# Five early expert tiles chosen on GpSimd and loaded by SyncE, two reorderings, and dummy products on TensorE

## The chip, the core and the metric

One core of a Trainium2 chip runs the whole kernel. The metric is the device time of one launch in microseconds, taken as the median of several executions. TensorE (PE) multiplies matrices, VectorE (DVE) and ScalarE (ACT) do elementwise work, GpSimd (POOL) does small elementwise work and the DMAs whose rows are chosen by an index, and SyncE (SP) issues plain DMAs. The five run their own instruction streams, each in its own order, and wait for one another through semaphores.

## What is computed

A gated cross-attention block followed by a mixture of experts, for 2048 tokens of 256 channels:

```
x = x + tanh(g_xattn) * attention(layernorm(x), ctx)          # 8 heads of 64, 1601 keys and a null key
x = x + tanh(g_ffn)   * experts(layernorm(x))
experts: e = argmax(softmax((x @ w_red) @ wg_n.T));  score = max(softmax(...))
         out = (gelu(x @ W1[e] + b1[e]) @ W2[e] + b2[e]) * score   # 8 experts, 256 -> 512 -> 256
```

Each token goes to one expert only. The kernel gathers the tokens of each expert into tiles of 128 rows, so that it multiplies each token by the weights of its own expert alone.

## The kernel before

**Attention.** The keys and queries are projected and normalised first (about the first 100 us). Then four blocks of 512 queries (`NQB = 4`) run through 52 steps each (4 pairs of heads times 13 tiles of keys): TensorE forms scores, ScalarE takes exponentials (L604), TensorE multiplies by the values (L838), and VectorE adds the exponentials up (L1231, `psum_added`) for the denominators. While one block is in attention, the block before it is finished, normalised and routed: VectorE works out each token's row in a DRAM table, `tokens_by_expert` (in the code `rows_dram`), which has a region for each expert, and GpSimd scatters the rows with four indirect DMAs (L537, `scattered`). The scatter of the third block ends just before the attention of the last block does.

**Early tiles.** When three of four blocks are scattered, some tiles of 128 rows are already full. The kernel picks `FIRST = 5` of them (`first_tiles`, L1383 to L1403) from the row counters `next_row`: the expert of each (`owner`), its first row (`tile_row`), and where the late tiles begin (`region_late`). In the kernel before, VectorE does this as 15 instructions right after its last add of attention; the instruction that writes `tile_row` raises `first_tiles_ready`. ScalarE waits for that, issues the five loads of the tiles into `xs[0..4]` (L701 to L703), and only then copies the weights of the first expert (`take_w1`, L671 to L675, each two copies at L674).

**An expert tile.** For tile j: TensorE turns the tile (`turn_xs`, L1006), VectorE or ScalarE copies it out (`copy_xsT`), TensorE forms the hidden layer (`hidden`, 16 products at L1016), ScalarE takes four gelus (`gelus`, L687), TensorE forms the output (`output`, 8 products at L1025), VectorE adds bias, gate and residual (`finish`, L1416 and L1419), and GpSimd scatters the result (`send`, L544). `output(j)` waits for `finish(j - 2)`, whose bank in PSUM it reuses.

**Between attention and the late tiles** (about 496 us to 548 us) the order is written by hand on each engine. VectorE, after `first_tiles`, inverts the last denominators (L1428), multiplies (L1430), takes statistics of the projected rows, normalises, and hands them on; TensorE projects the rows (L1000) as soon as `attnT` is there and goes on with the early tiles, with the turning of the last block (`turn_x2`), its gate logits (`logits`, L878) and its ranks (`ranks`, L886 to L887) in between. VectorE's `choose` and `place` turn those into rows, GpSimd scatters the last block (`scattered` reaches 16 tiles), and VectorE works out the 18 late tiles (L1460 to L1486, `tiles_ready`). Only then does VectorE do `finish(2)`, `finish(3)` and `finish(4)` (L1487). SyncE waits for `tiles_ready` and for the scatter and loads tile 5 (L414), the first of the late ones, which then run in a loop over six buffers to the end.

**Other things that the change touches.** SyncE issues the last two pieces of W2 and then the bias `b2bc` (L404, `in_b2`; VectorE waits for it before `finish(0)`). ScalarE's order for the early tiles stands at L704 to L721; among it is `scale_x1` (L618), which writes half of the normalised rows of the last block (`xn2_ready`), and `keep_x2T`. `keep_warm` (L734) issues products of the identity with some data into a place that nobody reads; before, it is called once, near the start. On GpSimd and VectorE, `link` lets an instruction raise a semaphore and makes the engine wait for it, so that the next one sees its result.

Of the kernel before, what the change touches and what calls it, by code (L numbers as in the profile page):

```python
# [7 lines left out]
ALU = mybir.AluOpType  # L8
# [8 lines left out]
P = 128  # L17
# [13 lines left out]
def flamingo_block(nc, x, ctx_768, mask, g_xattn, g_ffn, g_norm, Wq, Wkv, null_kv, q_scale, k_scale,  # L31
# [37 lines left out]
    with ExitStack() as ctx:  # L69
        def sb(name, shape, dt=F32):  # L70
            return ctx.enter_context(nc.sbuf_tensor(name, shape, dt))
# [146 lines left out]
        def by_expert(name):  # L218
# [17 lines left out]
        full_tiles, full_scan, full_start, full_end, region_late, to_next = (  # L236
            sb(f"{n}", [P, E]) for n in ("full_tiles", "full_scan", "full_start", "full_end", "region_late", "to_next"))
        passed, passed_rows = (sb(n, [P, FIRST, E]) for n in ("passed", "passed_rows"))
        first_owner, first_row = (sb(n, [P, FIRST]) for n in ("first_owner", "first_row"))
# [107 lines left out]
        def _(sp):  # L347
# [22 lines left out]
            def load_w2(c):  # L370
                sp.dma_start(w2[c].rearrange("p (e n) -> p e n", e=E),
                             W2[:, c * P:(c + 1) * P, :].rearrange("e p n -> p e n")).then_inc(in_w2, 16)
# [29 lines left out]
            for c in range(2, HC):  # L402
                load_w2(c)
            sp.dma_start(b2bc, b2.rearrange("e c -> (e c)").rearrange("(a n) -> a n", a=1).to_broadcast([P, E * C])  # L404
# [22 lines left out]
        def _(pool):  # L427
# [17 lines left out]
            def later_constants():  # L445
                pool.memset(ones[:, :], 1.0)
                pool.memset(before[:, :], 1.0)
                pool.memset(null_col[:, :], 0.0)
                pool.memset(empty_rows[:, :], 0.0)
# [64 lines left out]

            for it in range(NQB):
# [20 lines left out]
                for j in range(TQ):  # L536
                    pool.indirect_dma_start(rows_dram, bass.IndirectOffsetOnAxis(of_tiles(slot_i, it * TQ + j, 1), 0),  # L537
                                            of_tile(rows, it, j), None, bounds_check=E * REGION - 1
                                            ).then_inc(scattered, 16)

# [11 lines left out]
        def _(act):  # L552
# [146 lines left out]
            act.wait_ge(scattered, 16 * TQ * (NQB - 1))  # L699
            act.wait_ge(den_ready, NQB * PAIRS + 2)  # L700
            for j in range(FIRST):  # L701
                r = act.value_load(tile_row[0:1, j:j + 1], min_val=0, max_val=E * REGION)
                act.dma_start(xs[j], rows_dram[bass.ds(r, P), :]).then_inc(xs_in[j], 16)  # L703
# [9 lines left out]
            copy_xsT(3, 3)  # L713
            scale_x1(NQB - 1, range(2))
            gelus(2, 2)
            keep_x2T(NQB - 1, 0)
            take_w1(4, 4)
# [14 lines left out]
        def _(pe):  # L732
# [318 lines left out]
            output(4, 4)  # L1051

# [8 lines left out]
            pe.wait_ge(tiles_ready, 1)  # L1061
            turn_xs(FIRST, FIRST, 0)
# [9 lines left out]
        def _(dve):  # L1072
# [310 lines left out]
            def first_tiles():  # L1383
                link(dve.tensor_tensor(full_cmp[:, :, :], next_row[:, :].unsqueeze(2).to_broadcast([P, E, FULL_BEFORE]),
                                       full_edges[:, :, :], ALU.is_gt))
                link(dve.tensor_reduce(full_tiles[:, :], full_cmp[:, :, :], AX.X, ALU.add))
                link(dve.tensor_tensor_scan(full_scan[:, :], ones[:, 0:E], full_tiles[:, :], 0.0, ALU.mult, ALU.add))
                link(dve.tensor_tensor(full_start[:, :], full_scan[:, :], full_tiles[:, :], ALU.subtract))
                dve.tensor_scalar(full_end[:, :], full_scan[:, :], float(FIRST), None, ALU.min)
                link(dve.tensor_scalar(full_start[:, :], full_start[:, :], float(FIRST), None, ALU.min))  # L1390
                dve.tensor_tensor(passed[:, :, :], full_end[:, :].unsqueeze(1).to_broadcast([P, FIRST, E]),
                                  slot_tile_no[:, 0:FIRST].unsqueeze(2).to_broadcast([P, FIRST, E]), ALU.is_le)
                link(dve.tensor_tensor(full_tiles[:, :], full_end[:, :], full_start[:, :], ALU.subtract))
                link(dve.tensor_scalar(to_next[:, :], full_tiles[:, :], -float(P), float(REGION), ALU.mult, ALU.add))
                dve.tensor_reduce(first_owner[:, :], passed[:, :, :], AX.X, ALU.add)
                link(dve.tensor_tensor(passed_rows[:, :, :], passed[:, :, :],
                                       to_next[:, :].unsqueeze(1).to_broadcast([P, FIRST, E]), ALU.mult))
                link(dve.tensor_reduce(first_row[:, :], passed_rows[:, :, :], AX.X, ALU.add))
                dve.tensor_copy(owner[:, 0:FIRST], first_owner[:, :])
                dve.scalar_tensor_tensor(tile_row[:, 0:FIRST], slot_tile_no[:, 0:FIRST], float(P), first_row[:, :],  # L1400
                                         ALU.mult, ALU.add).then_inc(first_tiles_ready, 1)
                dve.scalar_tensor_tensor(region_late[:, :], full_tiles[:, :], float(P), region_row[:, :],
                                         ALU.mult, ALU.add)  # L1403

            first_tiles()

# [14 lines left out]

            last_block = NQB - 1
# [33 lines left out]
            choose(last_block)  # L1456
            place(last_block)
# [29 lines left out]
            for j in range(2, FIRST):  # L1487
                finish(j, j)
# [40 lines left out]
```

## Time and profile before

| | us |
|---|---|
| median of 3 runs | 627.73 |
| lowest and highest | 627.72, 628.21 |
| the profiled execution | 629.1 |
| its span, first to last instruction | 627.2 |
| mean granted TensorE clock | 0.983 of full |

The profiled execution is 1.9 us longer than its own span, and 1.4 us longer than the median. Times in the rows below are microseconds from the start of the span. A row of the timeline has the start, the duration, the engine, the line of the code, the operation, what it writes and reads, how many instructions are merged into the row, and in brackets how long the engine stood idle before it and what released it.

### The profile page before, as it was taken

The numbers are of one execution on the slowest core, as the hardware profiler recorded it, in microseconds if no ns is written. First come the engines' busy times: TensorE is split into PE (matmuls) and PEld (weight loads), VectorE is DVE, ScalarE is ACT, GpSimd is POOL, SyncE is SP. The second block draws the span as 40 slices with busy tenths as digits, with TensorE's granted clock in tenths as the row PEclk, the third lists the DMA queues.
The fourth block names the chain that finished last, engine by engine and source line by source line (L and its number), as shares of the span: only waits on it lengthen the run. The fifth ranks groups of instructions, "written<-read, shape, count | busy, mean of one in ns | idle before, by whom it ended". The sixth has DMA issues, their size and how long they took to land.

```text
span 627.2 us, 10368 instructions
## 1 busy us (share of the span) xinstructions
PE 587.5 (94%) x3348; PEld 277.8 (44%) x3349; DVE 459.8 (73%) x714; ACT 360.5 (57%) x482; POOL 156.0 (25%) x189
## 2 busy tenths in 40 slices
PE   6899998999999999999999999999999969499995
PEld 3344553333332522342443243252234358299995
DVE  2797996878888689869868888968996982513332
ACT  1345766666766477756556766647775336245661
POOL 1766874000000061103016102006210210502222
PEclk9999999999999999999999999999999989779999
DMA  8800999999300000005000002200000730423320
GB/s 261 284 2 6 360 376 376 376 375 376 113 1 18 18 1 18 13 7 217 1 17 17 0 17 81 70 0 0 0 0 0 253 100 2 145 75 93 95 77 23
DMA packets 37785, 66.82 MB, mean 107 GB/s; under 512 B 3093, under 2 KB 11510, under 8 KB 37624
## 3 DMA queue, kind: packets, MB, share of 16 engines
q1 hardware_dynamic: 32990, 57.76, 26.8%
q0 software_dynamic: 2384, 6.31, 2.7%
q10 hardware_dynamic: 2378, 2.34, 1.4%
q8 instruction: 17, 0.28, 0.2%
q14 instruction: 16, 0.13, 0.1%
HBM read 20.89 MB, written 43.28 MB: 102 GB/s over the span
## 4 chain that ended last, share of the span: by engine, by line
PE 69%; DVE 14%; POOL 6%; issue 6%; ACT 3%; ACTq 1%; DMA 1%; DVEq 0%; POOLq 0%
PE bank L838 22%; PE pairbank L824 17%; PE bank L1016 7%; PE pairbank L1025 6%; PE bank L856 3%; DVE region L1231 3%; DVE region L1236 3%; POOL region L522 3%; PE pairbank L782 2%; PE pairbank L783 2%; POOL rows L525 2%; ACT region L604 2%; PE bank L795 1%; PE bank L849 1%; PE bank L878 1%
## 5 line engine op out<-in xcount | busy, mean ns | idle before, releaser
L604 ACT ACTIVATE region<-pairbank,key_bias,sim_scale 128x1024 f32<-128x1024 f32 (+1 forms) x208 | 241.7, 1202 | 139.3 <-PE pairbank L824 123.4
L1231 DVE TENSOR_TENSOR region<-region 128x1024 f32<-128x1024 f32 (+1 forms) x176 | 219.9, 1249 | 34.2 <-ACT region L604 28.1
L838 PE MATMUL bank<-region,v 128*64 128x512 f32 (+1 forms) x832 | 201.9, 605 | 1.5 <-ACT region L604 1.4
L824 PE MATMUL pairbank<-q_now,kT 64*128 64x512 f16 (+1 forms) x1248 | 154.8, 378 | 4.8 <-ACT region L604 4.5
L824 PEld LDWEIGHTS pairbank<-q_now,kT 64*128 64x128 f16 (+1 forms) x1248 | 51.9, 95 | 126.6 <-ACT region L604 60.4
L838 PEld LDWEIGHTS bank<-region,v 128*64 128x64 f32 (+1 forms) x832 | 50.3, 136 | 105.0 <-issue 99.6
L1016 PE MATMUL bank<-region 128*128 128x128 f32 x368 | 50.2, 295 | 7.1 <-ACT region L674 3.6
L518 POOL TENSOR_TENSOR st_w<-st_w,minus_half 128x4 f32<-128x4 f32 x4 | 4.1, 1035 | 205.5 <-DVE st_w L1271 205.5
L1016 PEld LDWEIGHTS bank<-region 128*128 128x128 f32 x368 | 48.9, 209 | 9.3 <-ACT region L674 5.8
L1236 DVE RECIPROCAL region<-bank 128x512 f32<-128x512 f32 x15 | 50.2, 3350 | 0.0
L499 POOL TENSOR_TENSOR inv_norm<-norm_sq,minus_half 128x8 f32<-128x8 f32 x29 | 48.6, 1676 | 2.5 <-POOL norm_sq L496 0.2
L687 ACT ACTIVATE region<-bank,b1t 128x128 f32<-128x128 f32 x92 | 26.2, 371 | 38.4 <-PE bank L1016 38.4
L537 POOL DMA_INDIRECT tokens_by_expert<-rows,slot_i x16 | 17.5, 1093 | 104.4 <-DVE rows L1331 70.5
L544 POOL DMA_INDIRECT out<-region x23 | 22.4, 974 | 60.1 <-DVE region L1419 59.5
L1416 DVE TENSOR_TENSOR region<-pairbank,kT 128x256 f32<-128x256 f32 x23 | 9.8, 425 | 35.5 <-PE pairbank L1025 34.7
L767 PE MATMUL pairbank<-region 128*128 128x512 f32 x52 | 25.9, 622 | 2.7 <-DVE region L1164 2.7
L1228 DVE TENSOR_TENSOR region<-region 128x1024 f32<-128x1024 f32 x16 | 19.5, 1221 | 9.1 <-ACT region L604 6.7
L1410 DVE COPY region<-bank 128x256 f32<-128x256 f32 x18 | 7.6, 424 | 24.8 <-PE bank L1006 24.8
L674 ACT ACTIVATE region<-w_first 128x512 f32 x23 | 14.6, 634 | 18.3 <-issue 13.2
L581 ACT ACTIVATE region<-pairbank 128x512 f32<-128x512 f32 x29 | 17.2, 595 | 12.9 <-PE pairbank L783 12.9
L1025 PE MATMUL pairbank<-kT,region 128*128 x92 | 24.5, 390 | 0.0
L580 ACT ACTIVATE v<-pairbank 128x512 f32<-128x512 f32 x13 | 7.8, 598 | 28.3 <-PE pairbank L770 24.5
(227 smaller groups left out, 620.6 us busy)
## 6 DMA issues: line engine op xcount, KB each, us to landing
tokens_by_expert<-empty_rows SPq DMA_DIRECT2D x8, 4369.0 KB, 33.8
region<-tokens_by_expert SPq DMA_DIRECT2D x18, 257.0 KB, 2.8
q_now<-q_later SPq DMA_DIRECT2D x12, 256.0 KB, 2.2
rows<-in_x SPq DMA_DIRECT2D x4, 512.0 KB, 10.2
w_first<-in_L_ffn_W SPq DMA_DIRECT2D x1, 2048.0 KB, 15.3
q_later<-in_L_ffn_W SPq DMA_DIRECT2D x1, 2048.0 KB, 7.6
kT<-in_L_ffn_W SPq DMA_DIRECT2D x2, 1024.0 KB, 7.2
region<-tokens_by_expert ACTq DMA_DIRECT2D x5, 257.0 KB, 3.2
```

Source lines behind the costliest of these rows:

```text
L499: pool.tensor_tensor(inv_norm[b][:, :], norm_sq[b][:, :], minus_half[:, 0:H], ALU.pow).then_inc(scale_ready, 1)
L544: pool.indirect_dma_start(out_rows, bass.IndirectOffsetOnAxis(xs[b][:, ROW - 1:ROW].bitcast(U32), 0), fin[b], None, bounds_check=N - 1, oo ...
L604: act.activation(probs[k % NP][0:r, :], pairbank[k % 2][0:r, :], ACT.Exp, bias=key_bias[0:r, kt:kt + 1], scale=sim_scale[0:r, :]).then_inc ...
L687: act.activation(hT[b % 2][:, m * P:(m + 1) * P], hidden_bank(b)[:, m * P:(m + 1) * P], ACT.Gelu, bias=b1t[:, bass.ds(e * HC + m, 1)]).the ...
L767: pe.matmul(out, chunk1T[b], wkv1[:, half * INNER:(half + 1) * INNER], start=True, stop=False)
L824: last = pe.matmul(pairbank[k % 2][0:r, i * QB:(i + 1) * QB], kT[channels, pair, of_key, kt * P:kt * P + r], q_now[channels, 2 * pair + of ...
L838: last = pe.matmul(bank[pair % 2][i * D:(i + 1) * D, :], v[0:r, kt, h * D:(h + 1) * D], probs[k % NP][0:r, i * QB:(i + 1) * QB], start=(kt ...
L1016: last = pe.matmul(hidden_bank(b)[:, m * P:(m + 1) * P], w1_now[b % 2][:, c, m * P:(m + 1) * P], xsT[b % 2][:, c * P:(c + 1) * P], start=( ...
L1025: last = pe.matmul(output_bank(b), hT[b % 2][:, m * P:(m + 1) * P], w2[m][:, bass.ds(e * C, C)], start=(m == 0), stop=(m == HC - 1))
L1228: dve.tensor_tensor(acc, probs[(k - 1) % NP], probs[k % NP], ALU.add).then_inc(psum_added, 2)
L1231: dve.tensor_tensor(acc[0:r, :], acc[0:r, :], probs[k % NP][0:r, :], ALU.add).then_inc(psum_added, 1)
L1236: dve.reciprocal(rden, bank[2][:, :]).then_inc(rden_ready, 1)
```

## The change

GpSimd chooses the five early tiles, in 29 small instructions placed after it has issued the scatter of the third block; VectorE's 15 instructions go, and VectorE waits for `first_tiles_ready` instead, ahead of its last denominators. SyncE issues the five loads instead of ScalarE, between the last pieces of W2 and the bias. `finish(2)` moves from behind `tiles_ready` to between `choose` and `place`. ScalarE does `gelus(2)` ahead of `scale_x1` and `take_w1(4)` ahead of `keep_x2T`. TensorE gets four dummy products after `output(4)` and five more after its wait for `tiles_ready`.

```diff
             for c in range(2, HC):
                 load_w2(c)
+
+            sp.wait_ge(first_tiles_ready, 1)
+            sp.wait_ge(scattered, 16 * TQ * (NQB - 1))
+            sp.wait_ge(pv_done, NQB * STEPS + NP)
+            sp.wait_ge(psum_added, NQB * STEPS + NP)
+            for j in range(FIRST):
+                r = sp.value_load(tile_row[0:1, j:j + 1], min_val=0, max_val=E * REGION)
+                if j == FIRST - 1:
+                    sp.wait_ge(den_ready, NQB * PAIRS + 2)
+                sp.dma_start(xs[j], rows_dram[bass.ds(r, P), :]).then_inc(xs_in[j], 16)
             sp.dma_start(b2bc, b2.rearrange("e c -> (e c)").rearrange("(a n) -> a n", a=1).to_broadcast([P, E * C])
...
+            def added(dst, a, b):
+                link(pool.tensor_tensor(dst, a, b, ALU.add))
+
+            def sum_of_experts(of):
+                added(of[:, :, 0:4], of[:, :, 0:4], of[:, :, 4:8])
+                added(of[:, :, 0:2], of[:, :, 0:2], of[:, :, 2:4])
+                added(of[:, :, 0:1], of[:, :, 0:1], of[:, :, 1:2])
+
+            def first_tiles():
+
+                link(pool.tensor_tensor(full_cmp[:, :, :], next_row[:, :].unsqueeze(2).to_broadcast([P, E, FULL_BEFORE]),
+                                        full_edges[:, :, :], ALU.subtract))
+                link(pool.tensor_scalar(full_cmp[:, :, :], full_cmp[:, :, :], 0.0, None, ALU.is_gt))
+                added(full_cmp[:, :, 0:6], full_cmp[:, :, 0:6], full_cmp[:, :, 6:12])
+                added(full_cmp[:, :, 0:3], full_cmp[:, :, 0:3], full_cmp[:, :, 3:6])
+                added(full_cmp[:, :, 0:1], full_cmp[:, :, 0:1], full_cmp[:, :, 1:2])
+                added(sums[:, 0, PAD:PAD + E], full_cmp[:, :, 0], full_cmp[:, :, 2])
+                for i in range(3):
+                    added(sums[:, i + 1, PAD:PAD + E], sums[:, i, PAD:PAD + E],
+                          sums[:, i, PAD - (1 << i):PAD - (1 << i) + E])
+                scan = sums[:, 3, PAD:PAD + E]
+                link(pool.tensor_tensor(full_start[:, :], scan, sums[:, 0, PAD:PAD + E], ALU.subtract))
+                link(pool.tensor_scalar(full_start[:, :], full_start[:, :], float(FIRST), None, ALU.min))
+                link(pool.tensor_scalar(full_end[:, :], scan, float(FIRST), None, ALU.min))
+                link(pool.tensor_tensor(full_start[:, :], full_end[:, :], full_start[:, :], ALU.subtract))
+                link(pool.tensor_tensor(passed[:, :, :], full_end[:, :].unsqueeze(1).to_broadcast([P, FIRST, E]),
+                                        slot_tile_no[:, 0:FIRST].unsqueeze(2).to_broadcast([P, FIRST, E]), ALU.subtract))
+                pool.tensor_scalar(passed[:, :, :], passed[:, :, :], 0.0, None, ALU.is_le)
+                link(pool.tensor_scalar(to_next[:, :], full_start[:, :], -float(P), float(REGION), ALU.mult, ALU.add))
+                link(pool.tensor_tensor(passed_rows[:, :, :], passed[:, :, :],
+                                        to_next[:, :].unsqueeze(1).to_broadcast([P, FIRST, E]), ALU.mult))
+                sum_of_experts(passed_rows)
+                sum_of_experts(passed)
+                link(pool.tensor_scalar(full_end[:, 0:FIRST], slot_tile_no[:, 0:FIRST], float(P), None, ALU.mult))
+                pool.tensor_copy(owner[:, 0:FIRST], passed[:, :, 0])
+                link(pool.tensor_tensor(full_end[:, 0:FIRST], full_end[:, 0:FIRST], passed_rows[:, :, 0], ALU.add))
+                pool.tensor_copy(tile_row[:, 0:FIRST], full_end[:, 0:FIRST])
+                link(pool.tensor_scalar(full_start[:, :], full_start[:, :], float(P), None, ALU.mult))
+                pool.tensor_tensor(region_late[:, :], full_start[:, :], region_row[:, :], ALU.add
+                                   ).then_inc(first_tiles_ready, 1)
...
+                if it == NQB - 2:
+                    first_tiles()
...
             act.wait_ge(first_tiles_ready, 1)
-            act.wait_ge(scattered, 16 * TQ * (NQB - 1))
-            act.wait_ge(den_ready, NQB * PAIRS + 2)
-            for j in range(FIRST):
-                r = act.value_load(tile_row[0:1, j:j + 1], min_val=0, max_val=E * REGION)
-                act.dma_start(xs[j], rows_dram[bass.ds(r, P), :]).then_inc(xs_in[j], 16)
             take_w1(0, 0)
...
             copy_xsT(3, 3)
+            gelus(2, 2)
             scale_x1(NQB - 1, range(2))
-            gelus(2, 2)
+            take_w1(4, 4)
             keep_x2T(NQB - 1, 0)
-            take_w1(4, 4)
...
             output(4, 4)
+            both_pairs = wo[:, 0:2, :].rearrange("p r n -> p (r n)")
+            keep_warm(4, both_pairs, pairbank[1][:, 0:INNER])
...
             pe.wait_ge(tiles_ready, 1)
+            keep_warm(5, both_pairs, pairbank[1][:, 0:INNER])
             turn_xs(FIRST, FIRST, 0)
...
-            first_tiles()
...
+            dve.wait_ge(first_tiles_ready, 1)
             last_block = NQB - 1
...
             choose(last_block)
+            finish(2, 2)
             place(last_block)
...
-            for j in range(2, FIRST):
+            for j in range(3, FIRST):
                 finish(j, j)
```

The diff also drops the small tiles that VectorE no longer writes, adds `sums` (with a GpSimd memset of 48 columns near the start) and an assertion on the sizes.

## Rows read from the trace of the kernel before

**Rows 1.** Busy time by stretch; per engine busy us, granted clock, DMA share, GB/s.
```profile
540.00:550.00 10.00, 5.54 (x15) 3.94 (x16) 3.15 (x7) 2.19 (x4) 5.84 (x6) 0.54 0.63 201
```
**Rows 2.** The chain that ended last: start, duration, engine, tile, line.
```profile
510.44 3.46 PE bank L1016 x16
...
548.90 3.77 PE bank L1016 x16
```
**Rows 3.** Timeline, 490 to 502 us, GpSimd and VectorE.
```profile
490.74 0.97 POOL L537 DMA_INDIRECT tokens_by_expert<-rows,slot_i  x1 [0.30 <-issue]
490.80 7.86 DVE L1231 TENSOR_TENSOR region<-region 128x1024 f32<-128x1024 f32 x6
...
498.58 0.25 DVE L1384 TENSOR_TENSOR full_cmp<-next_row,full_edges 128x96 f32<-128x96 f32 x1
...
501.14 1.75 DVE L1428 RECIPROCAL region<-bank 128x256 f32<-128x256 f32 x1
```
**Rows 4.** Timeline, GpSimd's small instructions near the start.
```profile
95.36 0.24 POOL L496 TENSOR_SCALAR norm_sq<-norm_sq 128x8 f32<-128x8 f32 x1 [0.38 <-DVE norm_sq L1156]
95.68 1.67 POOL L499 TENSOR_TENSOR inv_norm<-norm_sq,minus_half 128x8 f32<-128x8 f32 x1
```
**Rows 5.** Timeline, GpSimd and VectorE around 433 us, 441 us and 515 us.
```profile
432.96 4.60 DVE L1231 TENSOR_TENSOR region<-region 128x1024 f32<-128x1024 f32 x3 [0.33 <-ACT region L604]
...
440.73 1.23 DVE L1231 TENSOR_TENSOR region<-region 128x1024 f32<-128x1024 f32 x1
440.88 1.95 POOL L527 TENSOR_TENSOR st_d<-st_d,minus_half 128x4 f32<-128x4 f32 x1 [1.33 <-DVE st_d L1289]
...
515.10 1.01 POOL L527 TENSOR_TENSOR st_d<-st_d,minus_half 128x4 f32<-128x4 f32 x1 [4.78 <-DVE st_d L1289]
```
**Rows 6.** Timeline, 502 to 524 us, ScalarE and TensorE.
```profile
502.31 4.89 ACTq L703 DMA_DIRECT2D region<-tokens_by_expert  x5
...
506.50 0.38 PE L1006 MATMUL bank<-ident,region 128*128 128x128 f32 x2
...
507.88 0.63 ACT L674 ACTIVATE region<-w_first 128x512 f32 x1 [13.22 <-issue]
...
513.74 0.38 PE L1006 MATMUL bank<-ident,region 128*128 128x128 f32 x2
...
514.64 2.02 PE L1016 MATMUL bank<-region 128*128 128x128 f32 x16 [0.52 <-issue]
...
518.70 2.02 PE L1016 MATMUL bank<-region 128*128 128x128 f32 x16 [1.81 <-ACT region L680]
...
522.98 1.08 ACT L618 ACTIVATE region<-rows,st_b,st_d 128x256 f32<-128x256 f32 x2
```
**Rows 7.** DMA issues, 486 to 562 us: count, KB each, median us to landing.
```profile
region<-tokens_by_expert ACTq DMA_DIRECT2D x5, 257.0 KB, 3.2
kT<-in_L_ffn_b SPq DMA_DIRECT2D x1, 1024.0 KB, 10.0
```
**Rows 8.** Timeline, VectorE, routing of the last block and the late tiles.
```profile
531.94 0.22 DVE L1307 TENSOR_TENSOR onehot<-tie,tiemax 128x32 f32<-128x32 f32 x1
...
532.98 0.19 DVE L1314 COPY count<-bank 128x32 f32<-128x32 f32 x1 [0.81 <-PE bank L887]
...
539.62 0.31 DVE L1486 TENSOR_SCALAR tile_row<-v 128x18 int32<-128x18 f32 x1
```
**Rows 9.** Timeline, TensorE, from the fifth output to the sixth.
```profile
541.49 1.21 PE L1025 MATMUL pairbank<-q_later,region 128*128 x2 [5.51 <-DVE region L1419]
...
547.67 0.66 PE L1006 MATMUL bank<-ident,region 128*128 128x128 f32 x2 [2.41 <-issue]
...
557.67 0.68 PE L1025 MATMUL pairbank<-q_later,region 128*128 x2
```
**Rows 10.** Timeline, TensorE, two products of 128x128 by 128x512 in a row.
```profile
79.81 1.02 PE L782 MATMUL pairbank<-region 128*128 128x512 f32 x2
80.67 1.02 PE L783 MATMUL pairbank<-region 128*128 128x512 f32 x2
```

More of the change, by code:

```diff
@@ L235, in flamingo_block @@
         full_cmp = sb("full_cmp", [P, E, FULL_BEFORE])
-        full_tiles, full_scan, full_start, full_end, region_late, to_next = (
-            sb(f"{n}", [P, E]) for n in ("full_tiles", "full_scan", "full_start", "full_end", "region_late", "to_next"))
+        full_start, full_end, region_late, to_next = (
+            sb(f"{n}", [P, E]) for n in ("full_start", "full_end", "region_late", "to_next"))
+        PAD = E // 2
+        sums = sb("sums", [P, 4, PAD + E])
         passed, passed_rows = (sb(n, [P, FIRST, E]) for n in ("passed", "passed_rows"))
-        first_owner, first_row = (sb(n, [P, FIRST]) for n in ("first_owner", "first_row"))
         owner = sb("owner", [P, SLOT_TILES], I32)
@@ L448, in later_constants @@
                 pool.memset(null_col[:, :], 0.0)
+                pool.memset(sums[:, :, :], 0.0)
                 pool.memset(empty_rows[:, :], 0.0)
@@ L515, in _ @@
+            assert FULL_BEFORE == 12 and E == 8
             for it in range(NQB):
@@ L1381, in _ @@
                 step(NQB - 1, k)
[L1383 to L1403, printed above, removed]
-            first_tiles()
             def copy_xsT(j, b):
```

## The prediction, made before the changed kernel ran

> **What bounds the kernel now.** I read the page's slices of the span first: TensorE is nine tenths busy nearly everywhere, except near the end of attention and in a hole at 536 to 553 us. There, in the stretch 540 to 550, it works 5.5 of 10 us at a granted clock of 0.54, its lower level of 1.2 GHz [rows 1]. The rest is steady: attention up to 496 us, and late tiles from 558 us on, one after the other on TensorE. The change touches nothing of either, so it is worth what it does to the moment at which the late tiles reach full pace. The chain that ended last runs through that hole on TensorE and through one other slow piece: `hidden(0)` at 510.44 takes 3.46 us where `hidden(1)` and `hidden(2)` take 2.02, and `hidden(5)` at 548.90 takes 3.77 [rows 2, 6]. Both follow a long idle time of TensorE: 3.56 us (506.88 to 510.44) ahead of the first, 5.51 us ahead of `output(4)` at 541.49, which waits for `finish(2)` [rows 2, 6, 9]. After 1.81 us of idle time, at 518.70, the clock had held [rows 6]. So three things set the end: when `hidden(0)` starts, what lies from there to the routing of the last block and to the load of tile 5, and at which clock `hidden(5)` and `hidden(6)` run.
>
> **The choice on GpSimd.** VectorE loses 15 instructions, from 498.58 to the reciprocal at 501.14, 2.56 us [rows 3]. GpSimd gains 29. It has issued the last scatter at 490.74 + 0.97 = 491.7 and can start at about 491.9 [rows 3]. Of the 29, 25 wait for their own end. The nearest row is a tensor_scalar of 8 columns, 0.24 us, whose follower starts 0.32 us after it [rows 4]. 25 x 0.32 + 4 x 0.24 = 9.0 us; the few of 24 to 96 columns will be longer. Bounds: 29 x 0.24 = 7.0 us below; above, 20 of the 29 are tensor_tensors, and those in the rows, powers of 4 and 8 columns, take 1.01 and 1.67 [rows 4, 5], which would make 23 us or more. An add isn't a power, so I take 9.0. Undisturbed, the choice ends at 491.9 + 9.0 = 500.9, no earlier than VectorE's did.
>
> But it won't be undisturbed. VectorE does six adds back to back from 490.80 to 498.66 [rows 3]. At 440.88 a GpSimd instruction of 4 columns took 1.95 us, while one such add ran beside it from 440.73 to 441.96; the same instruction took 1.01 at 515.10 [rows 5]. The difference of 0.94 is the rest of the add. In return three adds at 432.96, with GpSimd at work, took 4.60 us and not 3 x 1.23 = 3.69 [rows 5]: the two take turns. A chain whose every link waits for the last gets one link in per add. So about 5 of the 29 are done when the adds end (each pushing the next add a little, to about 499.1), and 24 remain: 9.0 - 5 x 0.32 = 7.4, which gives 499.1 + 7.4 = 506.5 for `first_tiles_ready`. The Trainium skill, "SBUF — State Buffer", section "SBUF: two separate sides", says this outright: VectorE's instructions with two tensors in SBUF and GpSimd's hold a shared pair of ports in turn, each for its whole length. It speaks against putting this chain beside those adds; by that rule the sum is the one below, and if the two only shared bandwidth it would be near the free case among the rivals.
>
> **Who waits for that.** VectorE's wait stands ahead of its last reciprocals, and everything it does afterwards is queued behind it. They start at 506.5 and not at 501.14: +5.4 us. TensorE, which projects with their result and in its order turns tile 0 only after that, turns it at 506.50 + 5.4 = 511.9. `hidden` follows a turn by 514.64 - 513.74 = 0.9 [rows 6], so `hidden(0)` starts at 512.8: **+2.4** against 510.44. It is less than 5.4 because ScalarE, which before issued five loads from 502.31 and started copying weights only at 507.88 [rows 6], now does it at about 507.2 and is done before the turn. The loads go to SyncE: the first is issued some 1.2 us after the tiles are chosen, as on ScalarE (502.31 against 501.1), so at 507.7, and lands 3.2 us later [rows 6, 7], at 510.9, ahead of the turn. The bias is queued behind the five, issued at about 512.5; with its 10.0 us [rows 7] it lands by 522.5, and `finish(0)` needs it near 525. Hidden, with 2 us to spare; without that cover VectorE would stand there.
>
> **The clock at the first tiles.** TensorE will stand idle for about 4.8 us ahead of the projection (its earlier work ends near 504.3, and it resumes at about 509.1), longer than the 3.56 us that brought the clock down before, so I let it fall again. Before, it came back within the 3.46 us of `hidden(0)`. If it comes back only in `hidden(1)`, that one takes 3.77 and not 2.02, and `hidden(2)`, which ScalarE gates otherwise, comes about 0.9 later still: +3.3. I take the middle, **+2.8**. From there to the gate logits TensorE's order is unchanged and shifts whole.
>
> **The reorderings.** `gelus(2)` ahead of `scale_x1` costs nothing: `scale_x1` ends at 524.06 and TensorE turns its rows only near 526.0 after `hidden(3)`; a gelu of 1.1 us in front leaves 0.8. `take_w1(4)` ahead of `keep_x2T` fills a wait of ScalarE. `finish(2)` takes 1.4 us (from 539.62 + 0.31 to 541.33, when `output(4)` is let go [rows 8, 9]) and moves into a gap of 0.82, from 532.16 to the ranks at 532.98 [rows 8]. **+0.6** on `place`, on the scatter behind it on GpSimd's queue, and on tile 5. In return `output(4)` follows `output(3)` at once; that alone brings nothing, as TensorE then waited for tile 5 (2.41 us [rows 9]) anyway.
>
> **The dummy products.** One costs 80.67 - 79.81 = 0.86 us at the full clock [rows 10]. In times of before, `output(4)` ends near 537.8, four products end at 541.2, when `tiles_ready` (539.93 + 0.6) is past, and five more at 545.5. Tile 5 is turned at 547.67 + 0.6 = 548.3. They delay nothing, and cut the idle time to 2.8 us, between 1.81 (held) and 3.56 (fell). I take it that the clock holds, as 2.8 is also broken up less than the 5.51 before. Then from the turn of tile 5 to `output(5)`: 0.9 + 2.0 for `hidden(5)`, 2.8 for turn and `hidden(6)`, together 5.7, where before 547.67 to 557.67 were 10.0 [rows 9]: **-4.3**.
>
> **The sum.** +2.8 + 0.6 - 4.3 = -0.9. The span goes from 627.2 to 626.3, and the profiled execution from 629.1 to 628.2. The median of the runs is 1.4 below the profiled execution; 627.73 - 0.9 = **626.8**. The ends of the clock at the first tiles make it 626.4 to 627.3.
>
> **Rivals.**
> - The dummies end too early (slower). Place: TensorE, from the fifth extra product to tile 5. If 2.8 us of idle time are enough for the clock to fall, `hidden(5)` and `hidden(6)` are as slow as before, the 4.3 are not won, and +3.4 stays: 631.1. It decides from an idle time somewhere between 1.81 and 3.56. That the change doesn't do what it says is this case. For it: the gap isn't closed, and a late scatter widens it.
> - GpSimd isn't held back. `first_tiles_ready` comes at 500.9, VectorE's tail starts as before, ScalarE is free of the five issues, `hidden(0)` starts at 506.50 + 0.9 = 507.4 at the full clock and ends at 509.4, not 513.90. -4.5 + 0.6 - 4.3 = -8.2: 619.5. If two links pass per add, about half of that, 623.5. Against it: both pairs in [rows 5].
> - GpSimd is late, but the clock doesn't fall before `hidden(0)`, as the projection breaks up the idle time: 512.8 + 2.0 = 514.8 against 513.90, so +0.9 + 0.6 - 4.3 = -2.8: 624.9.
>
> **How the numbers follow.** The forecast 0.42, the early end of the dummies 0.25, GpSimd not held back (wholly or half) 0.20, no fall of the clock 0.13. What a measurement of this kernel can tell from no change is about 0.2%, 1.3 us, so 626.5 and 629.0 are the edges. Faster: 0.20 + 0.13 + about 0.12 of the forecast's own (its lower end and a choice that takes 7.0 us, 2 us less) = 0.45. Slower: 0.24 of the dummies' case and 0.02 of the forecast's, 0.26. The rest, 0.29, is no change. The range takes in the half of the second rival and most of the whole, and the first with some low clock at `hidden(2)` on top: 620.5 to 631.5. The forecast's own range is 625.5 to 628.5.
>
> **What would show it.** In the trace after: GpSimd's links one per add up to about 499, then every 0.32 us; VectorE idle from about 499.1 until GpSimd's last link, near 506.5; `hidden(0)` near 512.8 at low clock; SyncE's five issues from about 507.7; `place` about 0.6 after the ranks; no idle time of TensorE between `output(3)` and the last dummy; about 2.8 us up to the turn of tile 5, and `hidden(5)` in 2.0 us. I am wrong if VectorE's reciprocals start before 503, if `hidden(0)` starts before 510, if `hidden(5)` takes 3.8, or if the links cost far from 0.32.

## The result and the profile after

| | before | after |
|---|---|---|
| median of 5 runs each | 627.73 us (627.53 to 628.50) | 631.23 us (630.21 to 632.71) |
| ratio, 95% interval | 1 | 1.0055 [1.0036, 1.0074] |
| profiled execution | 629.1 us | 632.42 us |
| its span | 627.2 us | 630.7 us |

The change makes the kernel 0.55% slower. The span grew by 3.5 us, and the timeline says where. This is the timeline of the kernel after, 490 to 513 us, GpSimd, VectorE, ScalarE, SyncE's queue and TensorE (start, duration, engine, line, operation, tiles, count, in brackets the idle time before it and what ended it; the line numbers are the new kernel's):

```profile
490.93 7.86 DVE L1285 TENSOR_TENSOR region<-region 128x1024 f32<-128x1024 f32 x6
...
491.87 0.48 POOL L537 TENSOR_TENSOR full_cmp<-next_row,full_edges 128x96 f32<-128x96 f32 x1
492.44 1.36 POOL L539 TENSOR_SCALAR full_cmp<-full_cmp 128x96 f32<-128x96 f32 x1
493.89 3.64 POOL L528 TENSOR_TENSOR full_cmp<-full_cmp 128x48 f32<-128x48 f32 x3
497.61 1.24 POOL L528 TENSOR_TENSOR sums<-full_cmp 128x8 f32<-128x8 f32 x1
498.93 0.76 POOL L528 TENSOR_TENSOR sums<-sums 128x8 f32<-128x8 f32 x3
...
505.33 0.20 POOL L565 TENSOR_TENSOR region_late<-full_start,region_row 128x8 f32<-128x8 f32 x1
...
505.57 1.76 DVE L1459 RECIPROCAL region<-bank 128x256 f32<-128x256 f32 x1 [6.78 <-POOL region_late L565]
...
506.57 5.25 SPq L414 DMA_DIRECT2D region<-tokens_by_expert  x5
...
507.84 4.19 PE L1051 MATMUL pairbank<-wo,region 128*128 128x256 f32 x8 [3.83 <-DVE region L1461]
511.82 0.63 PE L1057 MATMUL bank<-ident,region 128*128 128x128 f32 x2
...
512.98 3.75 PE L1067 MATMUL bank<-region 128*128 128x128 f32 x16 [0.52 <-issue]
```

While VectorE's six adds run, up to 498.79, GpSimd gets through six instructions, one in each add: an add of 8 columns takes 1.24 us there and 0.76 / 3 = 0.25 us right after. (The row of three that starts at 493.89 is named after its first form: its adds have 48, 24 and 8 columns.) The other 23 follow from 498.93 to 505.53, 0.29 us each. VectorE stands idle for 6.78 us and starts its reciprocals at 505.57 instead of 501.14 [rows 3]; `hidden(0)` starts at 512.98 instead of 510.44 [rows 2], 2.54 us late, and still at the low clock.

The same view, 521 to 562 us, VectorE and TensorE:

```profile
521.65 2.02 PE L1067 MATMUL bank<-region 128*128 128x128 f32 x16 [1.81 <-ACT region L736]
...
534.90 0.22 DVE L1361 TENSOR_TENSOR onehot<-tie,tiemax 128x32 f32<-128x32 f32 x1
535.66 0.42 DVE L1446 TENSOR_TENSOR region<-pairbank,kT 128x256 f32<-128x256 f32 x1 [0.55 <-issue]
536.12 0.48 DVE L1449 SCALAR_TENSOR_TENSOR region<-region 128x256 f32<-128x256 f32 x1
536.52 0.18 DVE L1368 COPY count<-bank 128x32 f32<-128x32 f32 x1
...
540.50 7.89 PE L787 MATMUL pairbank<-wo,ident 128*128 128x512 f32 x18
551.08 0.69 PE L1057 MATMUL bank<-ident,region 128*128 128x128 f32 x2 [2.69 <-DMA region<-tokens_by_expert]
552.34 3.75 PE L1067 MATMUL bank<-region 128*128 128x128 f32 x16 [0.56 <-issue]
...
557.12 3.78 PE L1067 MATMUL bank<-region 128*128 128x128 f32 x16 [0.60 <-ACT region L743]
...
561.11 0.66 PE L1076 MATMUL pairbank<-q_later,region 128*128 x2
```

And its busy time by stretch, TensorE (per stretch: length, busy, granted clock, DMA share, GB/s):

```profile
550.00:551.00 1.00, 0.00 (x0) 1.00 0.97 292
551.00:552.00 1.00, 0.69 (x2) 0.50 0.98 298
```

`hidden(2)` is 2.95 us later than before (521.65 against 518.70, [rows 6]) and the one-hot likewise (534.90 against 531.94, [rows 8]). `count`, the first step of `place`, is 3.54 later (536.52 against 532.98, [rows 8]): `finish(2)` in front of it adds 0.6. The nine dummy products (two matmuls each) run without a gap behind `output(4)` and end at 548.39; then TensorE has nothing to do for 2.69 us until tile 5 lands. Its clock is still full in the microsecond from 550 and at its lower level, 1.2 GHz, in the next. So `hidden(5)` and `hidden(6)` take 3.75 and 3.78 us, and `output(5)` starts at 561.11 instead of 557.67 [rows 9]: 3.44 us late, which is the whole loss of the span. (0.13 us of it isn't the change's: the six adds start at 490.93 here and at 490.80 before [rows 3].)

### The profile page after: what moved, and what is told of

It is laid out like the page before. It is cut to its first block, busy times and chain, and to the rows that moved or that the text cites. A ratio compares the mean times of both kernels' runs of the same rounds, so it can differ in the third digit from the quotient of the medians.

```text
span 630.7 us, 10418 instructions
## 1 busy us (share of the span) xinstructions
PE 595.8 (94%) x3366; PEld 281.6 (45%) x3367; DVE 457.9 (73%) x699; ACT 361.1 (57%) x482; POOL 167.9 (27%) x219
## 4 chain that ended last, share of the span: by engine, by line
PE 68%; DVE 12%; POOL 9%; issue 6%; ACT 2%; DMA 2%; DVEq 0%; ACTq 0%; POOLq 0%; SPq 0%
PE bank L889 22%; PE pairbank L875 17%; PE bank L1067 7%; PE pairbank L1076 5%; PE bank L907 3%; DVE region L1290 3%; POOL region L576 3%; PE pairbank L833 2%; PE pairbank L834 2%; POOL rows L579 2%; DVE region L1285 2%; ACT region L660 2%; PE bank L846 1%; PE bank L900 1%; PE bank L929 1%
```

## The experiments

The theory after the result: (1) VectorE's adds hold GpSimd to one link per add, so the choice ends 4.4 us later than on VectorE; (2) the loss comes from VectorE's wait, which holds back work that needs nothing of the choice; (3) the dummies bring nothing because they end 2.7 us before tile 5. The rivals: GpSimd's chain is late because its links are slow, whatever VectorE does; the loads on SyncE cost something; the dummies themselves delay something. In the kernels below, "before" and "after" are the two kernels of this case. Each ratio is taken against the kernel before as measured beside it on the same chip: its median was 627.33 us beside experiments 1, 2, 3 and 7, 627.65 beside 4, 5, 6 and 10, and 628.86 beside 8, 9 and 11. As these differ by 1.5 us, a difference between medians of two groups, or to the median of after, is good to 1 or 2 us only.

**1. Only the choice on GpSimd.** Before, with `first_tiles` on GpSimd and VectorE's wait; loads, orders and idle time as they were.

```
+                if it == NQB - 2:
+                    first_tiles()
...
-            first_tiles()
...
+            dve.wait_ge(first_tiles_ready, 1)
```

> The kernel before with the choice of the early tiles on GpSimd (and VectorE's wait for it), nothing else of the change: ScalarE still issues the five loads, finish(2) stays late, no dummy products. If the late choice behind VectorE's adds is the cost, GpSimd is done near 505.5 us as in the changed kernel, ScalarE issues from 506.7 and copies weights only from 512.3 (5.6 us after its first issue, as before), and hidden(0) starts near 514.8 instead of 510.44: +4.4, 632.1. If the choice is harmless and the loads on SyncE are what costs, 627.7.

Measured 631.73 us, ratio 1.0059 [1.0034, 1.0085]: this part alone costs some 4 us (4.4 between the medians, 3.7 by the ratio), as much as the whole change does (1.0055). The timeline of this kernel shows VectorE behind the choice, and ScalarE's five loads too:

```profile
506.80 1.76 DVE L1452 RECIPROCAL region<-bank 128x256 f32<-128x256 f32 x1 [6.76 <-POOL region_late L556]
...
507.93 4.91 ACTq L750 DMA_DIRECT2D region<-tokens_by_expert  x5
...
516.07 3.55 PE L1063 MATMUL bank<-region 128*128 128x128 f32 x16 [2.92 <-ACT region L721]
```

VectorE's idle time is that of the whole change, 6.76 against 6.78 us. (All times of this execution are 1.25 us late, as its attention ended later: 492.18 and not 490.93 for the six adds.) Here `hidden(0)` waits in addition for ScalarE's weights, which are copied only after the loads.

**2. Only the loads on SyncE.** Before, with the choice on VectorE as it was.

```
+            sp.wait_ge(first_tiles_ready, 1)
...
+            for j in range(FIRST):
...
+                sp.dma_start(xs[j], rows_dram[bass.ds(r, P), :]).then_inc(xs_in[j], 16)
...
-                act.dma_start(xs[j], rows_dram[bass.ds(r, P), :]).then_inc(xs_in[j], 16)
```

> The kernel before with the five loads issued by SyncE, nothing else of the change: VectorE still chooses, done near 501.1 us. If the loads on ScalarE were what held hidden(0) back, it starts at the turn of tile 0 plus 0.9, near 507.4, and at the full clock, since TensorE's idle time ahead of it shrinks from 3.6 us to under 1: 2.0 us instead of 3.46. -4.6 up to the routing, the hole ahead of tile 5 as before: 623.1. If SyncE brings the tiles later than ScalarE did (behind the pieces of W2), hidden(0) starts after 510 and the time is 627.7 or more.

Measured 622.77 us, ratio 0.992 [0.9889, 0.9951]: -4.6 us. The timeline of this kernel:

```profile
502.32 0.63 ACT L683 ACTIVATE region<-w_first 128x512 f32 x1 [7.49 <-DVE tile_row L1404]
502.37 5.25 SPq L412 DMA_DIRECT2D region<-tokens_by_expert  x5
...
507.57 2.02 PE L1020 MATMUL bank<-region 128*128 128x128 f32 x16 [0.52 <-issue]
...
543.06 0.41 PE L1010 MATMUL bank<-ident,region 128*128 128x128 f32 x2 [2.10 <-issue]
544.03 3.52 PE L1020 MATMUL bank<-region 128*128 128x128 f32 x16 [0.56 <-issue]
```

ScalarE copies its weights at 502.32, where before it did so at 507.88 behind its loads [rows 6]. `hidden(0)` starts 2.87 us sooner, at the full clock, and ends at 509.6 and not at 513.9. So the loads cost nothing on SyncE; they are the part of the change that pays, and the choice on GpSimd takes back more than they bring.

**3. The wait moved.** After, with VectorE's wait for the choice not ahead of its reciprocals but just ahead of `finish(0)`, which is the first to need a tile.

```
-            dve.wait_ge(first_tiles_ready, 1)
             last_block = NQB - 1
...
+            dve.wait_ge(first_tiles_ready, 1)
             dve.wait_ge(in_b2, 16)
```

> The changed kernel with one edit: VectorE's wait for GpSimd's choice stands ahead of finish(0) instead of ahead of the last reciprocals. If that wait carried the delay into the projection, the reciprocals start near 500 us while GpSimd is still done near 505.5; tile 0 is loaded at 509.8 (issue at 506.6 plus 3.2), and hidden(0) starts near 510.8 instead of 512.98: -2.2 against the changed kernel, 629.0. If the delay comes in through the loads, hidden(0) stays at 513 and the time at 631.2.

Measured 628.75 us, ratio 1.0005 [0.9984, 1.0026], 2.5 us below the median of after. The timeline of this kernel:

```profile
498.88 1.76 DVE L1458 RECIPROCAL region<-bank 128x256 f32<-128x256 f32 x1 [1.18 <-PE bank L900]
...
509.52 3.75 PE L1067 MATMUL bank<-region 128*128 128x128 f32 x16 [0.52 <-issue]
```

The reciprocals start as soon as TensorE gives their input, and `hidden(0)` starts 3.46 us sooner than after. Attention accounts for 1.09 of that, as it ended earlier in this execution (the six adds start at 489.84 and not at 490.93); 2.4 are left for the wait, near the 2.2 expected. It isn't as soon as in experiment 2: the tiles are still chosen only at 504.4 here, 6.7 us behind the end of the adds, as after, and loaded after that. So the place of the wait carries about 2.5 us; what is left against experiment 2 starts with the late loads. Counted from the start of the adds, `hidden(0)` comes at 19.68 us here and at 16.59 there (507.57 - 490.98): 3.1 us later, and at the low clock.

**4. Adds that need only one tensor of SBUF.** After, with the second operand of the last six adds read from PSUM instead of SBUF; GpSimd's chain is untouched. The exponentials that these six adds should sum are then missing from the denominators of the last block, so the results of this kernel are wrong and only its times count.

```
+                    if isinstance(blk, int) and blk == NQB - 1:
+                        dve.tensor_tensor(acc[0:r, :].rearrange("p (i q) -> p i q", i=2),
+                                          acc[0:r, :].rearrange("p (i q) -> p i q", i=2),
+                                          bank[3][0:r, :].unsqueeze(1).to_broadcast([r, 2, QB]), ALU.add
+                                          ).then_inc(psum_added, 1)
+                        return
                     dve.tensor_tensor(acc[0:r, :], acc[0:r, :], probs[k % NP][0:r, :], ALU.add
...
```

> The changed kernel, but VectorE's last six adds take their second operand from a PSUM bank instead of the exponentials, so that each lasts about as long and has only one tensor in SBUF; this leaves the last exponentials out of the denominators. If the two engines take turns because VectorE's add has both tensors in SBUF, GpSimd now runs undisturbed: its 29 instructions take about 0.29 us each from 492 us and end near 500.6 instead of 505.5. The reciprocals start about 4.9 us earlier, hidden(0) near 507.5 at the full clock: some 5 to 6 us faster than the changed kernel, 625 to 626. If GpSimd's instructions are simply slow next to a busy VectorE, or slow by themselves, the choice still ends near 505.5 and the time stays at 631.2.

Measured 622.76 us, ratio 0.9926 [0.9899, 0.9953]. The timeline of this kernel, VectorE and GpSimd:

```profile
491.40 7.83 DVE L1286 TENSOR_TENSOR region<-region,bank 128x1024 f32<-128x1024 f32 x6
...
492.33 0.36 POOL L537 TENSOR_TENSOR full_cmp<-next_row,full_edges 128x96 f32<-128x96 f32 x1
...
493.34 0.88 POOL L528 TENSOR_TENSOR full_cmp<-full_cmp 128x48 f32<-128x48 f32 x3
...
500.98 0.20 POOL L565 TENSOR_TENSOR region_late<-full_start,region_row 128x8 f32<-128x8 f32 x1
...
507.48 2.02 PE L1067 MATMUL bank<-region 128*128 128x128 f32 x16 [0.52 <-issue]
```

The adds take as long as after (7.83 against 7.86 us), and GpSimd works beside them at its own pace: three links (48, 24 and 8 columns) take 0.88 us and not 3.64. The choice is done at 501.2, 8.9 us after its start, about when it was done on VectorE before (501.1). So the links aren't slow by themselves; what holds them is the second tensor that the adds read from SBUF. By the Trainium skill, "SBUF — State Buffer", section "SBUF: two separate sides", a VectorE instruction that reads two tensors of SBUF and one of GpSimd's have a pair of ports in turn, each for its whole length. On GpSimd's side the trace agrees: 1.24 us for an 8-column link beside the one kind of add, 0.29 us per link beside the other. On VectorE's side nothing shows: the six adds took 7.86 us with the links of after beside them and 7.86 without any [rows 3]. The time is lower than the 625 to 626 I expected, as I had counted only the earlier start of `hidden(0)`, 5.5 us. At the full clock it also takes 2.02 us and not 3.75, so `hidden(2)` starts at 514.29 and not at 521.65, 7.4 us sooner; and in this execution `hidden(6)` took 2.05 us and not 3.78.

**5. No dummies.** After without the nine products.

```
-            keep_warm(4, both_pairs, pairbank[1][:, 0:INNER])
...
-            keep_warm(5, both_pairs, pairbank[1][:, 0:INNER])
```

> The changed kernel without the nine dummy products. If they bring nothing because the clock falls all the same, the time stays at 631.2, and in the profile hidden(5) takes about 3.8 us as with them. If they shorten the low stretch in part of the executions, the median is 1 to 2 us longer, 632 to 633.

Measured 630.65 us, ratio 1.005 [1.003, 1.0069]; after stands at 1.0055 [1.0036, 1.0074]. The nine products bring nothing that can be measured, and cost nothing. The timeline of this kernel:

```profile
549.47 0.66 PE L1057 MATMUL bank<-ident,region 128*128 128x128 f32 x2 [10.31 <-issue]
550.70 3.75 PE L1067 MATMUL bank<-region 128*128 128x128 f32 x16 [0.56 <-issue]
```

TensorE is idle for 10.31 us ahead of tile 5, and `hidden(5)` takes 3.75 us, as it does with the dummies.

**6. Twelve dummies.** After, with eight instead of five at the second place.

```
-            keep_warm(5, both_pairs, pairbank[1][:, 0:INNER])
+            keep_warm(8, both_pairs, pairbank[1][:, 0:INNER])
```

> The changed kernel with eight dummy products after the wait for tiles_ready instead of five. Three more cost 3 x 0.86 = 2.6 us and fill the 2.7 us that were left idle ahead of tile 5. If it was this idle time that let the clock fall, hidden(5) and hidden(6) now take 2.0 us each: up to 4.3 us less, 627 to 628. If the clock falls for another reason, or the products bring nothing, 631.2.

Measured 628.02 us, ratio 0.9994 [0.9974, 1.0013], 3.2 us below the median of after. The timeline of this kernel:

```profile
540.48 10.46 PE L787 MATMUL pairbank<-wo,ident 128*128 128x512 f32 x24
551.04 0.44 PE L1057 MATMUL bank<-ident,region 128*128 128x128 f32 x2
552.04 2.02 PE L1067 MATMUL bank<-region 128*128 128x128 f32 x16 [0.56 <-issue]
...
554.89 2.05 PE L1067 MATMUL bank<-region 128*128 128x128 f32 x16 [0.60 <-ACT region L743]
```

Tile 5 is turned at the same moment (551.04 against 551.08), but with no idle time ahead of it the clock holds, both `hidden` run in 2.0 us, and `output(5)` starts at 556.99, 4.1 us sooner than after. The idea of the dummies was right, and their number was wrong.

**7. `finish(2)` and the nine dummies, without the move to GpSimd.** Before with these two parts.

```
             choose(last_block)
+            finish(2, 2)
             place(last_block)
...
+            keep_warm(4, both_pairs, pairbank[1][:, 0:INNER])
...
+            keep_warm(5, both_pairs, pairbank[1][:, 0:INNER])
...
```

> The kernel before with finish(2) between choose and place and the nine dummy products, nothing else of the change. place starts 0.6 us later after the ranks. If an idle time of about 2.7 us between the last dummy and tile 5 lets the clock fall, hidden(5) takes 3.8 us and the sum is +0.6: 628.3. If the dummies hold the clock, hidden(5) and hidden(6) take 2.0 each: +0.6 - 4.3, 624.0.

Measured 627.72 us, ratio 1.0002 [0.9984, 1.002]. The timeline of this kernel:

```profile
549.13 0.44 PE L1006 MATMUL bank<-ident,region 128*128 128x128 f32 x2 [2.89 <-DMA region<-tokens_by_expert]
550.14 3.65 PE L1016 MATMUL bank<-region 128*128 128x128 f32 x16 [0.56 <-issue]
```

The gap is there as well, 2.89 us, and the clock falls in it. So the dummies' failure doesn't hang on the late choice.

**8. ScalarE's new order alone.** Before, with `gelus(2)` ahead of `scale_x1` and `take_w1(4)` ahead of `keep_x2T`.

```
+            gelus(2, 2)
             scale_x1(NQB - 1, range(2))
-            gelus(2, 2)
+            take_w1(4, 4)
             keep_x2T(NQB - 1, 0)
-            take_w1(4, 4)
```

> The kernel before with only ScalarE's new order: gelus(2) ahead of scale_x1, take_w1(4) ahead of keep_x2T. If a gelu of 1.1 us in front of scale_x1 is covered by hidden(3), the time stays where it was, 627.7, and the turn of the last block starts as long after hidden(3) as before. If scale_x1 is then late, the turn, the logits and tile 5 come up to 1.1 us later: 628.8.

Measured 628.13 us, ratio 1.0008 [0.999, 1.0025]: no change. `scale_x1` ends at 525.9 and TensorE turns its rows at 526.4, right behind `hidden(3)`, so the gelu in front of it is covered with 0.5 us to spare.

**9. Both costs mended.** After, with the wait of experiment 3 and the dummies of experiment 6.

> The changed kernel with both mends: VectorE's wait for the choice ahead of finish(0), and eight dummy products instead of five at the second place. If the two costs are separate, the gains add up: 631.2 - 2.5 - 3.2, some 625.5. If the clock falls anyway in TensorE's idle time ahead of tile 0 and that is all that counts, 627 to 628.

Measured 625.28 us, ratio 0.9965 [0.9946, 0.9983], 5.9 us below the median of after; 2.5 and 3.2 make 5.7. As ratios to the kernel before, the two mends alone take 0.50 and 0.61 points off the 1.0055 of after, and both together 0.90, each good to about 0.2 to 0.3. So the two costs add up as separate costs would, within the noise; an overlap of some 1 us isn't excluded.

**10. The parts that pay.** Before, with the loads on SyncE, `finish(2)` behind `place`, and ten dummies; the choice stays on VectorE.

```
             choose(last_block)
             place(last_block)
+            finish(2, 2)
...
+            keep_warm(4, both_pairs, pairbank[1][:, 0:INNER])
...
             pe.wait_ge(tiles_ready, 1)
+            keep_warm(6, both_pairs, pairbank[1][:, 0:INNER])
             turn_xs(FIRST, FIRST, 0)
...
```

> The kernel before with the loads on SyncE, VectorE still choosing, finish(2) moved only behind place (ahead of the late tiles, not into the ranks), and ten dummy products (four and six) up to tile 5. If the reading is right, the three effects add up: -4.6 at hidden(0), nothing for finish(2), as tiles_ready 1.4 us later is still ahead of the scatter that tile 5 waits for, and up to -4.3 for a clock that holds: 618 to 620. If finish(2) in that place or the products delay tile 5, 622 or more, no better than the loads on SyncE alone.

Measured 620.68 us, ratio 0.9894 [0.987, 0.9918]: 1.1% faster than before, and just above the range I had given. The timeline of this kernel:

```profile
507.12 2.02 PE L1020 MATMUL bank<-region 128*128 128x128 f32 x16 [0.52 <-issue]
...
534.53 8.75 PE L740 MATMUL pairbank<-wo,ident 128*128 128x512 f32 x20
543.11 0.38 PE L1010 MATMUL bank<-ident,region 128*128 128x128 f32 x2
544.06 2.02 PE L1020 MATMUL bank<-region 128*128 128x128 f32 x16 [0.56 <-issue]
...
546.90 2.05 PE L1020 MATMUL bank<-region 128*128 128x128 f32 x16 [0.60 <-ACT region L696]
```

No late `hidden` runs at the low clock any more. The gain over experiment 2 is 2.1 us between the medians and not the 4 or so of two slow `hidden`: in the profiled execution of experiment 2 only `hidden(5)` was slow (3.52 us), and `hidden(6)` took 2.05.

**11. The same with `finish(2)` ahead of `place`, and twelve dummies.**

> The kernel before with the loads on SyncE, VectorE choosing, finish(2) between choose and place as the change has it, and twelve dummy products. Against finish(2) behind place: if the finish is longer than the wait for the ranks that it fills, place starts 0.6 us later and tile 5 too, 621.3 where that one took 620.7; in the profile place starts about 1.6 us after the one-hot instead of 1.0. If it fits in the gap, 620.7 or less.

Measured 620.45 us, ratio 0.9893 [0.9869, 0.9917], the same as experiment 10. In the trace `count` comes 1.63 us after the one-hot here and 1.04 in experiment 10, so `finish(2)` does hold `place` back by 0.6, and the load of tile 5 is issued at 540.18 instead of 539.67. Yet the tile is turned at 543.19 against 543.11. TensorE's weight loads for that turn say why. The timeline of experiment 10, then of this one:

```profile
542.79 0.14 PEld L1010 LDWEIGHTS bank<-ident,region 128*128 128x128 f32 x1 [0.34 <-DMA region<-tokens_by_expert]
```
```profile
543.19 0.20 PEld L1010 LDWEIGHTS bank<-ident,region 128*128 128x128 f32 x2 [0.69 <-DMA region<-tokens_by_expert]
```

In experiment 10 the tile was there by 542.79, and the product of the turn had to wait for the dummies until 543.11. Here it came at 543.19 and was turned at once. So the load did come 0.4 us later with `finish(2)` ahead of `place`, and the dummies of experiment 10 hid 0.3 of it.

## Why the prediction was wrong

I forecast 626.8 us and got 631.23. The sum had three terms:

| | predicted | measured |
|---|---|---|
| VectorE's reciprocals start | 506.5 | 505.57 |
| turn of tile 0 | 511.9 | 511.82 |
| `hidden(0)` starts, takes | 512.8, low clock | 512.98, 3.75 |
| `hidden(2)` against before | +2.8 | +2.95 |
| SyncE's first load issued | 507.7 | 506.57 |
| `finish(2)`, on `place` | +0.6 | +0.6 |
| idle time ahead of tile 5 | 2.8 | 2.69 |
| `hidden(5)`, `hidden(6)` take | 2.0 each | 3.75, 3.78 |
| `output(5)` against before | -0.9 | +3.44 |

- **The step that failed** is the last one of "The dummy products": "I take it that the clock holds", worth -4.3. I had the idle time right to 0.1 us, and the trace of before said only that 1.81 us hold and 3.56 do not [rows 2, 6]. I placed 2.8 on the wrong side. The reason I gave, that the idle time is broken up less than the 5.51 us before, carries nothing: in the kernel after, the clock was full all through the dummies (1.00 from 540 to 551 us) and fell at the end of the one unbroken piece behind them. None, nine and twelve dummies (experiment 5, after, experiment 6) give 3.75, 3.75 and 2.02 us for `hidden(5)`. Without the term the sum is +3.4, and the first rival gave 631.1 for just this case. Where the clock did hold, in experiment 6, the turn of tile 5 to `output(5)` took 5.95 us, near the 5.7 of the sum.
- **The choice on GpSimd** went as written: one link per add, then a steady pace. The end came at 505.5 and not 506.5, because six links and not five were through when the adds ended, the others took 6.6 us and not 7.4, and the adds weren't pushed back (498.79, not 499.1). Experiment 4 shows the cause, and experiment 1 the price by itself.
- **Who waits for that**: the wait holds VectorE's tail, shown by experiment 3. I had the reciprocals 0.9 us too late and `hidden(0)` 0.2 too early, so two small errors cancelled there: the projection from the reciprocals to the turn took 6.25 us against 5.36 before (505.57 to 511.82, 501.14 to 506.50 [rows 3, 6]). TensorE was at the lower clock in it, after 3.83 us without work (I had 4.8): the turn itself took 0.63 us and not 0.38 [rows 6]. The sum had no term for that.
- **The clock at the first tiles**: +2.8 taken from 2.4 and 3.3, +2.95 measured. It fell, as before, but neither case came true: `hidden(1)` ran in 2.02 us, so the 3.3 were out, and the rest is 2.54 at the start of `hidden(0)` and 0.4 from its 3.75 us, where before it took 3.46. That the middle fits is luck; the share of the clock by itself was not isolated.
- **The reorderings**: `finish(2)` costs 0.6 in the trace, and ScalarE's order nothing (experiment 8, with 0.5 us to spare where I had 0.8).
- **The second rival** (GpSimd isn't held back) fell by the links themselves. Experiment 4, which makes its condition true, starts `hidden(0)` at 507.48, where it had said 507.4.
- **What I didn't draw out**: the prediction has the loads off ScalarE only inside that rival. Left to itself, with the choice on VectorE, this part brings 4.6 us (experiment 2).

## What to carry to other kernels

Before a chain of small instructions goes to GpSimd, look at what VectorE does in that stretch: here adds of two SBUF tensors let in one link each, and six links of the 29 took about as long as the six adds. Put a wait in front of the first instruction that needs it, not at the head of the engine's remaining program. Dummy products must reach to the moment at which the awaited data lands, after every shift of the same change; where the trace shows one idle time that the clock stood and a longer one that it didn't, close the gap instead of betting on a length in between.

## What I had not expected

- An idle time of 2.1 to 2.9 us ahead of tile 5 brought the clock down in every trace that has one with the clock full before it: 2.10 (experiment 2), 2.39 (experiment 8), 2.44 (experiment 3), 2.69 (after), 2.89 (experiment 7), 2.90 (experiment 4), with `hidden(5)` at 3.47 to 3.75 us. In experiment 2 the granted clock was full from 541 to 544 us, just after `output(4)`, and at the lower level by 545. After 1.81 us it held, again at 521.65 in the kernel after.
- How long the clock stays low differs: `hidden(6)` took 3.78 us after and in experiment 5, 2.05 in the profiled executions of experiments 2, 3, 4, 7 and 8. So a fall of the clock costs one or two slow `hidden`, 1.5 to 3.5 us (3.52 - 2.02 in experiment 2; 3.75 + 3.78 - 2.02 - 2.05 after). The clock can also fall inside attention, with TensorE at work: the granted clock was 0.55 from 246 to 248 us and 0.59 from 248 to 250 in the profiled execution of experiment 1, the one whose attention ended 1.25 us late; in the kernel after it was full there. The kernels whose traces show no fall from the first tiles to tile 5 also scatter least: 620.25 to 621.40 over 6 runs of experiment 10 and 620.42 to 620.81 over 5 of experiment 11, where 25 runs of before, beside experiment 1, ranged from 625.55 to 630.16. That the clock is the cause of the scatter is argued, not shown.
- VectorE's six adds took 7.86 us before and after, although GpSimd's instructions took turns with them; I had expected them to end 0.3 us later. Three such adds had taken 4.60 us at 432.96 [rows 5], but GpSimd's instructions beside those were of 256 columns, 0.7 to 1.7 us each.
- The bias of 1024 KB landed 6.3 us after its issue on SyncE, where it took 10.0 before [rows 7].
